# Turning two rounded rows by transposing DMA instead of TensorE and ScalarE

**Trace summary.** How to read it: one execution, slowest core, us unless ns; L and a number is a source line. 1 busy time by engine, 2 the same in 40 slices (tenths; PEclk the granted TensorE clock), 3 DMA queues, 4 the chain that set the end, 5 groups by cost and what they waited for, 6 DMA issues and landing times. The chain is left out here.

```text
span 2579.5 us, 45188 instructions
## 1 busy us (share of the span) xinstructions
PE 2477.8 (96%) x16389; PEld 1476.7 (57%) x16450; DVE 2189.3 (85%) x4035; ACT 1796.9 (70%) x2820; POOL 1073.0 (42%) x1236
## 2 busy tenths in 40 slices
PE   7999999999999999999999999979999999999984
PEld 4555566566566566556656656655555555555542
DVE  7999788888888889989978888656899999999986
ACT  7887587587687578667857757623777777777764
POOL 1223233233233222333323323312677777777762
PEclk9999999999999999999999999989999999999987
DMA  6553343332344254244333224223000000000000
GB/s 189 174 185 140 123 151 127 123 135 105 124 152 131 75 181 147 100 172 144 112 111 127 94 95 148 78 85 124 13 25 22 22 25 21 21 25 22 18 13 17
DMA packets 95869, 251.23 MB, mean 97 GB/s; under 512 B 10144, under 2 KB 37920, under 8 KB 86560
## 3 DMA queue, kind: packets, MB, share of 16 engines
q1 hardware_dynamic: 95648, 248.35, 27.9%
HBM read 212.14 MB, written 36.18 MB: 96 GB/s over the span
## 5 line engine op out<-in xcount | busy, mean ns | idle before, releaser
L993 DVE SCALAR_TENSOR_TENSOR m_xbc<-m_raw,m_cw,m_xbc 128x512 f32<-128x512 f32 x960 | 809.9, 844 | 142.5 <-ACT m_xbc L762 121.3
L214 PE MATMUL m_pj<-m_xs,wide 128*128 128x512 f16 x1536 | 583.3, 380 | 0.7 <-ACT m_xbc L762 0.7
L216 PE MATMUL m_pj<-m_xs,wide 128*128 128x512 f16 x1536 | 582.9, 379 | 0.0
L215 PE MATMUL m_pj<-m_xs,wide 128*128 128x512 f16 x1536 | 582.7, 379 | 0.0
L422 POOL COPY m_tails<-m_raw 128x3 f32<-128x3 f32 x320 | 92.5, 289 | 748.9 <-ACT m_xbc L762 748.6
L761 ACT ACTIVATE m_raw<-m_pj 128x512 f32<-128x512 f32 x320 | 188.9, 590 | 191.0 <-PE m_pj L216 190.5
L216 PEld LDWEIGHTS m_pj<-m_xs,wide 128*128 128x128 f16 x1536 | 150.4, 98 | 181.7 <-issue 0.8
L767 ACT ACTIVATE m_xbc<-m_xbc 128x512 f32<-128x512 f32 x320 | 200.9, 628 | 75.1 <-DVE m_xbc L993 73.8
L762 ACT ACTIVATE m_xbc<-m_pj,m_cb,m_cw 128x512 f32<-128x512 f32 x320 | 246.6, 771 | 0.0
L214 PEld LDWEIGHTS m_pj<-m_xs,wide 128*128 128x128 f16 x1536 | 153.5, 100 | 160.8 <-issue 8.1
L215 PEld LDWEIGHTS m_pj<-m_xs,wide 128*128 128x128 f16 x1536 | 150.5, 98 | 152.3 <-issue 0.8
(11 more groups left out here) (245 smaller groups left out, 5552.6 us busy)
## 6 DMA issues: line engine op xcount, KB each, us to landing
wide<-parts SPq DMA_DIRECT2D x56, 1536.0 KB, 8.2
m_cumB<-cums SPq DMA_DIRECT2D x64, 512.0 KB, 3.8
m_ecB<-ecums SPq DMA_DIRECT2D x128, 128.0 KB, 3.0
parts<-wide SPq DMA_DIRECT2D x8, 1536.0 KB, 7.9
m_xin<-in_x SPq DMA_DIRECT2D x8, 1024.0 KB, 11.5
m_xr<-in_x SPq DMA_DIRECT2D x8, 1024.0 KB, 7.3
late<-in_w1T SPq DMA_DIRECT2D x16, 512.0 KB, 5.3
x<-m_xr SPq DMA_DIRECT2D x32, 256.0 KB, 2.0
```

Of the source, the lines that this page charges most:

```text
L214: eng.matmul(out, ahi(k), bhi(k), start=(k == 0), stop=False)
L215: eng.matmul(out, ahi(k), blo(k), start=False, stop=False)
L216: mm = eng.matmul(out, alo(k), bhi(k), start=False, stop=(k == n - 1))
L993: dve.scalar_tensor_tensor(out=acc, in0=raw[t % 2][:, k:k + T], scalar=cw[:, ch:ch + 1, k], in1=acc, op0=ALU.mult, op1=ALU.add).then_inc(S ...
```

**Timings so far.**

| | before |
|---|---|
| time, median of 3 | 2582.6 us (2580.98 to 2583.22) |
| the profiled execution's own time | 2581.26 us |
| its span | 2579.5 us |
| TensorE busy | 2477.8 us (96%) |
| VectorE busy | 2189.3 us (85%) |
| ScalarE busy | 1796.9 us (70%) |
| GpSimd busy | 1073.0 us (42%) |
| DMA over the span | 251.23 MB, 97 GB/s |

**Task.**

```python
def act_quant_fake(x):
    scale = 127.0 / jnp.clip(jnp.max(jnp.abs(x), axis=-1, keepdims=True), 1e-05)
    return jnp.clip(jnp.round(x * scale), -128.0, 127.0) / scale

def bitlinear(x, w, b):
    dqx = act_quant_fake(x)
    dqw = weight_quant_fake(w)      # -1, 0 or 1 times one scale
    return jnp.einsum('btd,hd->bth', dqx, dqw) + b

h = layernorm(x, ln1_g, ln1_b)      # 512 wide
h = bitlinear(h, w1, b1)            # 512 -> 2048
h = jax.nn.gelu(h, approximate=False)
h = layernorm(h, ln2_g, ln2_b)
h = bitlinear(h, w2, b2)            # 2048 -> 512
...
x = x + mixer(rmsnorm(x)); x = layernorm(x)
x = layernorm(x + cross_attention(x, ctx))
x = layernorm(x + h)
```

**Patch.** The rounded rows are turned by two DMAs per turn with transpose=True, from SBUF to SBUF, issued by SyncE after VectorE set hq and ScalarE set h2q. TensorE's transposes of both rows, ScalarE's two kinds of copies and the bf16 identity are gone. TensorE's products wait for the transfers' semaphores, the writers of hq and h2q for the transfers that read them. ScalarE's squares use the same buffer as h2q, so the Square waits for the h2q transfer of the chunk before.

```diff
@@ -1527,6 +1525,16 @@
                     load(m + 2, cc + 2, n)
                 if isinstance(m, int):
                     late_weights(m)
+                if live(3, age, cc):
+                    sp.wait_ge(S["hq_set"], m - 2)
+                    if live(4, age, cc):
+                        sp.wait_ge(S["f1_full"], (m - 4) * 4 + 4)
+                    sp.dma_start(hqT[:, :].rearrange("p (k t) -> p k t", k=KD), hq[:, :], transpose=True).then_inc(S["hqT_in"], 16)
+                if live(5, age, cc):
+                    sp.wait_ge(S["h2_set"], m - 4)
+                    if live(6, age, cc):
+                        sp.wait_ge(S["f2_full"], m - 5)
+                    sp.dma_start(h2T[:, :].rearrange("p (k t) -> p k t", k=KF), h2q[:, :], transpose=True).then_inc(S["h2T_in"], 16)
                 if live(6, age, cc):
                     sp.wait_ge(S["out_set"], m - 6 + 1)
                     at = chunk_row(cc - 6) if cc >= 6 else chunk_row(cc + 2) - T
...
@@ -1652,18 +1657,6 @@
                     pe.wait_ge(S["p_done"], m - 1)
                     turn_p(0)
 
-                if live(4, age, cc):
-                    if isinstance(m, int) and m == 4:
-                        pe.wait_ge(S["const_set"], 3)
-                    pe.wait_ge(S["hq_set"], m - 4 + 1)
-                    if not isinstance(m, int) or m >= 7:
-                        pe.wait_ge(S["h2T_put"], (m - 7) * 2 + 2)
-                    if live(5, age, cc):
-                        pe.wait_ge(S["h1_set"], (m - 5) * 4 + 4)
-                    for k in range(KD):
-                        tr = pe.transpose(bank16[6][:, k * P:(k + 1) * P], hq[:, k * P:(k + 1) * P], ident16[:, :])
-                    tr.then_inc(S["hq_T"], 1)
-
                 if live(2, age, cc):
                     turn_p(1)
 
@@ -1676,7 +1669,9 @@
                     tr.then_inc(S["xT"], 1)
 
                 if live(4, age, cc):
-                    pe.wait_ge(S["hqT_put"], m - 4 + 1)
+                    pe.wait_ge(S["hqT_in"], (m - 4 + 1) * 16)
+                    if live(5, age, cc):
+                        pe.wait_ge(S["h1_set"], (m - 5) * 4 + 4)
                     if not isinstance(m, int) or m >= 7:
                         pe.wait_ge(S["fst_"], (m - 7) * CH["fst_"] + 1)
                     first_product(0)
@@ -1705,18 +1700,6 @@
                                 mm = pe.matmul(bank[3 + gr][s * HD:(s + 1) * HD, j * P:(j + 1) * P], V[0:M_CTX, b, h * HD:(h + 1) * HD],
                                                PT[0:M_CTX, h, :], start=True, stop=True)
                         mm.then_inc(S["pv_full"], 1)
-
-                if live(6, age, cc):
-                    pe.wait_ge(S["h2_set"], m - 6 + 1)
-                    if live(4, age, cc):
-                        pe.wait_ge(S["h1_set"], (m - 4) * 4 + 4)
-                    else:
-                        pe.wait_ge(S["fst_"], (m - 7) * CH["fst_"] + 1)
-                    for gr in range(2):
-                        for i in range(8):
-                            k = gr * 8 + i
-                            tr = pe.transpose(bank16[5 + gr][:, i * P:(i + 1) * P], h2q[:, k * P:(k + 1) * P], ident16[:, :])
-                        tr.then_inc(S["h2_T"], 1)
 
                 if live(0, age, cc):
                     b = cc // NC
@@ -1735,7 +1718,11 @@
                     fold(1, 3)
 
                 if live(6, age, cc):
-                    pe.wait_ge(S["h2T_put"], (m - 6) * 2 + 2)
+                    pe.wait_ge(S["h2T_in"], (m - 6 + 1) * 16)
+                    if live(4, age, cc):
+                        pe.wait_ge(S["h1_set"], (m - 4) * 4 + 4)
+                    elif m > 6:
+                        pe.wait_ge(S["fst_"], (m - 7) * CH["fst_"] + 1)
                     for k in range(KF):
                         mm = pe.matmul(bank[5][:, :], h2T[:, k * P:(k + 1) * P], w2q[:, k, :], start=(k == 0), stop=(k == KF - 1))
                     mm.then_inc(S["f2_full"], 1)
@@ -1776,9 +1763,6 @@
                     fold_high(1, 0)
                 if live(2, age, cc):
                     put_p(0)
-                if live(4, age, cc):
-                    act.wait_ge(S["hq_T"], m - 4 + 1)
-                    act.activation(hqT[:, :], bank16[6][:, 0:DM], ACT.Copy).then_inc(S["hqT_put"], 1)
                 if live(2, age, cc):
                     put_p(1)
                 if live(0, age, cc):
@@ -1800,20 +1784,20 @@
                 if second:
                     fold_high(1, 2)
                     fold_high(1, 3)
-                if live(6, age, cc):
-                    for gr in range(2):
-                        act.wait_ge(S["h2_T"], (m - 6) * 2 + gr + 1)
-                        act.activation(h2T[:, gr * 1024:(gr + 1) * 1024], bank16[5 + gr], ACT.Copy).then_inc(S["h2T_put"], 1)
                 hid = h1[:, cc % 2, :]
                 if live(4, age, cc):
 
                     act.wait_ge(S["h1_set"], (m - 4) * 4 + 4)
                     act.activation(hid, hid, ACT.Gelu, accum_out=gsum[:, :]).then_inc(S["gelu"], 1)
                     act.wait_ge(S["est"], (m - 4) * CH["est"] + 1)
+                    if live(6, age, cc):
+                        act.wait_ge(S["h2T_in"], (m - 6 + 1) * 16)
                     act.activation(squares[:, :], hid, ACT.Square, bias=nm[:, 0:1], accum_out=gsq[:, :]).then_inc(S["squared"], 1)
                 if live(5, age, cc):
                     if live(4, age, cc):
                         act.wait_ge(S["squared"], m - 4 + 1)
+                    elif live(6, age, cc):
+                        act.wait_ge(S["h2T_in"], (m - 6 + 1) * 16)
                     act.wait_ge(S["qst"], (m - 5) * CH["qst"] + 6)
                     act.activation(h2q[:, :], h1[:, (cc - 5) % 2, :], ACT.Copy, bias=-MAGIC).then_inc(S["h2_set"], 1)
                 if live(4, age, cc):
@@ -1992,7 +1976,7 @@
                     behind("dst_", m - 3, 11)
                     dve.tensor_scalar(hx, hx, qs[:, 0:1], MAGIC, ALU.mult, ALU.add).then_inc(S["dst_"], 1)
                     if gelued:
-                        dve.wait_ge(S["hq_T"], m - 3)
+                        dve.wait_ge(S["hqT_in"], (m - 3) * 16)
                     behind("dst_", m - 3, 12)
                     dve.tensor_scalar(hq[:, :], hx, -MAGIC, None, ALU.add).then_inc(S["hq_set"], 1)
                 if attended:
```

More of the change, by code:

```diff
@@ L1394, in attention_ffn @@
         bank = [ctx.enter_context(nc.psum_tensor(f"a_bank{i}", [P, 512], F32)) for i in range(8)]
-        bank16 = [b[:, :].bitcast(BF16) for b in bank]
         kf = sb("kf", [P, B, 2, KD, H * M_CTX], F16)
@@ L1428, in attention_ffn @@
         b1, g2, n2 = (sb(n, [P, DF]) for n in ("b1", "g2", "n2"))
-        ident16 = sb("ident16", [P, P], BF16)
         half = sb("half", [P, 1])
@@ L1445, in attention_ffn @@
             "xT xhi xlo sc_full p_sub p_exp p_done pstep ptT ptput pv_full ohi olo wo_full "
-            "cst x2_set dst_ hq_set hq_T hqT_put f1_full h1_set gelu est squared h_norm qst h2_set h2_T h2T_put f2_full fst_ out_set stored0 stored1").split()}
+            "cst x2_set dst_ hq_set hqT_in f1_full h1_set gelu est squared h_norm qst h2_set h2T_in f2_full fst_ out_set stored0 stored1").split()}
         def split_matmul(eng, out, a_hi, a_lo, b_hi, b_lo, n):
@@ L1541, in _ @@
         def _(pool):
[L1542 to L1546, removed]
+            pool.memset(half[:, :], -0.5).then_inc(S["const_set"], 1)
+            pool.wait_ge(S["const_set"], 1)
             pool.wait_ge(S["bo_in"], 16)
```

**Predicted.** VectorE's list was taken to set the 24.2 us turn, TensorE close behind. Sixteen turns 1.6 us longer (26 us) plus about 10 us in the last turns gave 2620 us, range 2594 to 2715 us.

**Effect.** Run time went up by 0.65%.

The changed kernel takes 2598.7 us (2595.05 to 2602.67) against 2581.95 us before (median of four executions; one more than in the table above): ratio 1.0065, 95% interval 1.0046 to 1.0083, so 16.7 us slower. The forecast was slower too, but by 37 us. The profiled execution is the slowest of the four, 2602.67 us.

A forecast was written before the change was run, and what follows sets the result against it.

The forecast's parts named there:

- the kernel would be slower, by the short transfer and not by the long one: Second phase: hq's transfer lengthens each turn by 1.6 us; h2q's has some 15 us to spare; slower by over 0.2%: 0.87.
- the case of a transfer of over 15 us: h2q's 512 KB transfer takes over 15 us, the second product waits too, time over 2700 us; chance one in six.
- the work taken from TensorE and ScalarE brings almost nothing: Second phase: dropping hq's and h2q's transposes (h2q's 1.07 us a turn) and their copies shortens no VectorE list; almost no gain.
- VectorE's own list sets the turn: Second phase: VectorE, busy 228.9 of 250 us with few gaps, sets the 24.2 us turn, TensorE close behind.
- The slack of 2.4 us: Between hq and VectorE's eviction of the first product: the turned row may arrive about 2.4 us after hq at no cost.
- the turned row comes 4 us after rounding: hq's transfer before the first product: wake-up, issue and turning atop a store's 2.0 us give 4 us; turn grows 1.6 us.
- The nearest row before: Profile row for a plain 256 KB store, landing 2.0 us after issue, from which the 4 us was extrapolated.
- sixteen turns carry a first product: Second phase: sixteen turns, each 1.6 us longer, add 26 us.
- the last turns add 10 us: End of the second phase: the last turns are short and show both transfers' latency, about 10 us more.

The follow-up runs named there:

- the delayed wide transfer: Against the changed kernel, SyncE issues the h2q transfer only after hqT has landed, some 1.2 us later; 2596.15 us, ratio 1.0055.

**Why the time grew by 16.7 us, and why the forecast of 37 us was wrong.**

**The main cause.** A small transfer was put between VectorE's rounded 512-wide row and the first product that needs it. The turned row used to come by TensorE and ScalarE 1.5 us after rounding; with the DMA the product began after 2.7 us, and TensorE stood idle for 1.0 to 1.4 us of a regular turn. With that transfer alone the kernel took 2597.7 us, nearly the whole loss; with the 512 KB transfer alone, 2581.8 us, no loss. With eight other transposes of TensorE moved into its wait it took 2587.6 us, 11 us less though the row landed no earlier. That gain is measured, its way is not shown: the regular turn stayed as it was (24.33 against 24.35 us), and most of what the profiled execution saved was two late landings of the transfer (over 4 us after its issue, not 2.4) that did not happen. With the row transferred twice, so that it comes 2.4 us later still, the kernel took 2686.7 us, 88 us more than with one transfer.

**That the kernel would be slower, by the short transfer and not by the long one.** Right, and shown by those two kernels. The long one landed after 4.4 us in the median, 10 us before the second product began; the case of a transfer of over 15 us, given one chance in six, did not come.

**That the work taken from TensorE and ScalarE brings almost nothing.** Right. With neither row turned and nothing put in its place the kernel took 2576.1 us, 6.6 us less than before, and the turn in the middle of the phase stayed at 24.21 us.

**That VectorE's own list sets the turn.** Wrong in the owner. By the chain of waits before the change, the ring of work that sets the turn runs through GpSimd: 15.3 us of the 24.2 us turn are its passes over the hidden row, its other sums and its power for the layer norm, and VectorE waited 12.2 us for the passes in 400 us (sixteen times 0.8). A late first product was paid out of that wait, which fell to 1.7 us. The slack of 2.4 us that the forecast allowed was therefore too small by most of those 0.8 us.

**That the turned row comes 4 us after rounding.** This is the term of the sum that failed most. The first product began after 2.7 us: issue straight after rounding, landing 2.4 us after the issue, the product 0.3 us behind it. The nearest row before, a plain 256 KB store that landed after 2.0 us, was much nearer than the doubling laid on it. The forecast let the row come 2.4 us after rounding for nothing, so 2.7 - 2.4 = 0.3 us a turn is left of its 4 - 2.4 = 1.6; measured were 0.14 us in a regular turn.
The Trainium skill, page "DMA: Bandwidth & Descriptors", section "Anatomy of one DMA — SWDGE (gpsimd) path", gives about 2.0 us fixed plus bytes over 436 GB/s, fitted on another issuing path; its estimate for 128 KB would be 2.3 us. The trace agrees with 2.4 us, although these were transposing and issued by SyncE; for 512 KB the estimate is 3.2 us and the trace shows 4.4.

**That sixteen turns carry a first product.** Wrong: 32 do. The count was taken from a misread size and not from the 128 evictions in the trace. It halved the sum and so hid part of the error in the latency: 1.6 us over 32 turns would have been 51 us in place of 26. That the forecast came as near as it did is luck to that extent.

**That the last turns add 10 us.** Too much. The profiled execution lost 2.3 us in the last four turns, with a late landing in them, and 3.2 us behind them. Of these, 0.95 us lie ahead of the last wide row, whose chain begins with a first product 1.1 us later; 1.7 us between its rounding and its product (4.4 us, 2.7 before); and 0.5 us in that product, which took 6.5 us, with more of it at 1.2 GHz. The wide row before it lost only 0.1 us (4.4 against 4.3).

**What the forecast left out.** The profiled execution was 21.4 us longer than that before, and 7.4 us of it, the largest share, lay at two late landings in the middle (a third lay near the end). The short transfer took 4.3 and 4.5 us instead of 2.4, TensorE stood for 3.2 and 3.6 us, and its granted clock was 1.2 GHz for 3.4 us; such a pair of turns was 3.7 us longer than before. With other work in the gap a late landing near the end left a wait of 2.2 us, the clock stayed at 2.4 GHz, and the two turns were 1.0 us over two regular ones, where the same two in the changed kernel were 2.3 us over. Late landings are not the whole story, though: in the profiled execution of the short transfer alone there was none, and it lost 15 us all the same, with the turn at 24.57 us. TensorE then had the wait and the wide row's 1.07 us of transposes both, and was busy or waiting for the row in 399.1 of 400 us.

**What stays open.** The profiled execution of the changed kernel had three late landings, that with TensorE's wait filled by other work one; how many the other executions had can't be told from their times (2595 to 2603 us and 2584 to 2592 us), nor whether other work in the wait avoids them. Of the 21.4 us by which the profiled executions differ, 2.8 us lie ahead of the first turned row and 1.7 us in the first turn, which was as long where no row was turned; these are probably not the change's.

**What to carry to other kernels.**

Before moving work off an engine, find the ring that sets the turn by following the chain of waits once around, not by the busiest engine: TensorE at 99% busy had nothing to give here. The transposing DMA took 2.4 us to land even for 128 KB, whatever it saved in work, so put such a transfer where the result is not wanted for many microseconds, as with the wide row (10 us to spare, no cost); where it has to be waited for, give the waiting TensorE other work: the kernel that did so had two thirds of the loss back, though by which way is open. Count the repeats of a turn from the trace before multiplying by them.

**What the hardware showed that was not expected.**

- Late landings of a 128 KB DMA went with an instruction fetch. In four profiles (the changed kernel, the short transfer alone, the filled wait, and the delayed wide transfer; 128 short transfers in all) seven landed after 4.0 to 4.5 us, and each had a 16 KB instruction fetch that began 1.8 to 2.5 us after its issue. None of the others took over 2.8 us. Such a fetch was not enough: with one 2.2 and 2.3 us after the issue two transfers landed after 2.4 us, one of them in the kernel with the short transfer alone. With the short row transferred twice, four of the second transfers took 2.9 to 3.5 us, with a fetch 0.3 to 0.9 us after their issue. That the fetch is the cause is likely by this, not shown.
- A transposing transfer holds SyncE's queue for 1.2 us (128 KB) and about 1.9 us (512 KB), where the plain store took 0.34 us before.
- Turning 16 blocks of 128x128 took 4.4 us to landing and 4 blocks 2.4 us, so (4.4 - 2.4) / 12 = 0.17 us for each further block; TensorE needs 1.07 us for 16. The Trainium skill, page "VectorE: DVE Perf Modes", section "The three transpose paths", gives 1.3 us for one block by DMA and 0.39 us on TensorE; neither figure can be multiplied by the number of blocks here.
- The length of a wait alone did not tell whether TensorE's clock fell. It was 1.2 GHz for 3.4 us at the waits of 3.6, 3.2 and 3.0 us of the changed kernel, and not at the wait of 2.2 us in the kernel with the filled gap. But the kernel before has a wait of 2.27 us near the start of its second phase, and there the clock fell for 3.4 us as well, as its timeline and window show:

```profile
1830.81 0.40 PE L1664 MATMUL a_bank<-a_ident,late 128*128 128x128 bf16 x4 [2.27 <-DVE late L1997]
```

```profile
1828.00:1840.00 12.00, 9.06 (x72) 5.80 (x71) 9.66 (x23) 5.92 (x9) 7.40 (x5) 0.86 0.00 0
```
